# Decoder layer on one core: setup and stage boundaries reordered, routing unrolled with its first two batches rearranged, the experts' first product in three float32r passes

## The chip, the cores and the metric

The kernel runs on one core of one Trainium2 chip, written directly in the engines' instruction queues: TensorE (PE), VectorE (DVE), ScalarE (ACT), GpSimd (POOL) and SyncE (SP), with semaphores between them. The metric is device time in microseconds for one execution; less is better.

## The reference

The input x has 4 batches of 512 rows of 128; a context has 154 rows per batch. Three blocks follow each other, each with a residual sum and a layer norm without gain:

```
x = layernorm(x + self_attention(x))            # 8 heads of 128, 2 latent key/value groups of 32, causal
x = layernorm(x + cross_attention(ctx, x))      # 16 heads of 64, keys = 512 rows of x and 154 of ctx
x = layernorm(x + moe(x))                       # 8 experts, top 2, capacity 640
# moe: logits = x @ w_g; top 2; rank = cumsum over the choices (all first choices, then all second);
#      kept if rank < 640; h = gelu(rows @ c_fc[e]); out = h @ c_proj[e]; weighted by the softmax of the two
```

In the self-attention q = x wq, k = (x wk_down) wk_up, v = (x wv_down) wv_up and the output is multiplied by wo. In the experts c_fc is 128 x 512 and c_proj 512 x 128.

## The kernel before

The program is a sequence of stages. Each stage is a block in which every engine has its own list of instructions; at a block's end all engines wait for each other. An object Count wraps a semaphore: done counts an instruction up, now(i, k) waits for the k-th count of round i, before waits for an earlier round, so that a buffer is free again.

**setup_stage** (from L97). SyncE issues ten loads, six of them counted on one semaphore (L131 to L136: wq, wk_up, wv_up, wo, wk_down, wv_down), then cq, ckv, xall and wg. GpSimd loads batch 0's x into xs (L145) and makes the constants, ident among the last. TensorE waits for 11 constants and all six loads, turns wq and the two up-projections (L184 to L188), then makes the combined weights pa and pv (L191, L194). ScalarE and VectorE split pa and wk_down into a high part of type float32r and a low part, the rest (L223 to L212); VectorE copies pv last (L215).

**self_stage** (from L408). TensorE turns batch 0's xs (L608), ScalarE and VectorE split it (L867, L999), and keys and queries are made of three float32r matmuls each, high by high, high by low and low by high (L598 to L600). 16 pair steps follow. SyncE stores zeros into three buffers in DRAM, then, batch by batch, value chunks from three rotating tiles vout (L571) and x1 (L575). At the end it stores the tails of all four batches, eight transfers (L581), and the last x1 (L586), and waits until all of them have landed. ScalarE ends with the copies of the value tails (L929) and X.row (L388).

**cross_stage** (from L1145). 32 steps, one per batch and pair of heads: TensorE makes maxima, scores and values, ScalarE the exponentials, GpSimd partial sums, VectorE maxima and reciprocals. SyncE loads the value tiles v from DRAM in each second step. At its end TensorE makes batch 0's output projection (L1341), and ScalarE copies it to t1 (L1382).

**close_stage** (from L1418), the routing, batch by batch in a loop over registers. TensorE: back (turn of t1, L1519), project(i + 1) (eight pairs of wout by oall, L1496), place(i - 1) (L1507 to L1513), turn of x2 (L1528), logits (L1533). VectorE: sum and norm (L1626 to L312), place(i - 1) (L1599 to L1620, which gives the slots), then the two best experts and the choice (L1640 to L1651). ScalarE copies between them. At the start TensorE waits until three constants of ScalarE (L1547 to L1549) and one of GpSimd are there. GpSimd scatters rows to their slots in DRAM, eight indirect DMAs per batch (L1688), as soon as a batch's slots and rows are there.

**expert_stage** (from L1728). For each expert TensorE makes h (L1809: four column blocks of two 320-wide fp32 matmuls), turns the next expert's rows (L1800) and makes y (L1822: five tiles, four matmuls each). ScalarE does the gelu (L1840), VectorE copies the turned rows (L1853, L1854) and scales y (L1863), GpSimd scatters y (L1783). **combine_stage** adds both results of a row, norms and stores; nothing of it is changed.

## Time and profile before

| what | us |
|---|---|
| median of three timed runs (959.31 to 963.07) | 962.56 |
| the profiled execution | 960.5 |
| its span, first to last instruction | 958.7 |
| TensorE busy | 828.1 (86%) |
| VectorE busy | 641.0 (67%) |
| GpSimd busy | 521.2 (54%) |
| ScalarE busy | 459.0 (48%) |

The profile is of one execution. Its clock share, PEclk, is the TensorE clock that was granted, as a share of the full speed. Busy shares over the whole span mix stages in which different engines set the pace, so the stages are read one by one.

### The profile page before, as it was taken

Reading aid. Unit: us, or ns where it says so; the run is one execution under the profiler, and the core shown is the slowest. Engines: PE = TensorE matmul, PEld = TensorE weight load, DVE = VectorE, ACT = ScalarE, POOL = GpSimd, SP = SyncE. Lnnn points to the kernel's source line nnn. Section 1 sums busy time; section 2 is a strip of 40 time slices with the busy share of each in tenths; the row PEclk is TensorE's granted clock in tenths of the full one; section 3 lists DMA queues with packets and bytes.
Section 4 is the critical chain, followed back from the end, with each engine's and each line's share of the span. In section 5 each row is a group of like instructions: output and inputs, shape, how many; then the busy total and the mean of one; then the engine's idle time right before and its main releaser. Section 6 shows DMA issues by size and latency. Waiting matters only on the chain. (4 is left out here: it accounts for less than half of the span.)

```text
span 958.7 us, 16610 instructions
## 1 busy us (share of the span) xinstructions
PE 828.1 (86%) x5488; PEld 505.9 (53%) x5488; DVE 641.0 (67%) x1061; ACT 459.0 (48%) x638; POOL 521.2 (54%) x363
## 2 busy tenths in 40 slices
PE   3777898986699999999999999999999988159980
PEld 3545565654456555655565555555555435147860
DVE  1656878676468788878887888788878547412325
ACT  1453656563456555555555565556565513113321
POOL 4121222120087868686868787778777814725452
PEclk9978999998899999999999999999999999569995
DMA  6990122222701110111011001101110010114324
GB/s 207 250 207 17 44 87 75 57 71 77 210 7 56 55 37 18 55 55 32 23 55 55 21 33 55 55 20 35 55 55 9 25 44 26 53 45 131 99 68 131
DMA packets 78394, 64.89 MB, mean 68 GB/s; under 512 B 5138, under 2 KB 66506, under 8 KB 78232
## 3 DMA queue, kind: packets, MB, share of 16 engines
q1 hardware_dynamic: 72632, 57.28, 21.4%
q0 software_dynamic: 3040, 6.11, 2.0%
q10 hardware_dynamic: 2688, 1.05, 0.4%
q8 instruction: 20, 0.33, 0.1%
q14 instruction: 14, 0.11, 0.0%
HBM read 35.59 MB, written 28.33 MB: 67 GB/s over the span
## 5 line engine op out<-in xcount | busy, mean ns | idle before, releaser
L1224 POOL TENSOR_TENSOR psum<-psum,probsx 128x1024 f32<-128x1024 f32 (+1 forms) x128 | 313.5, 2449 | 11.1
L402 DVE TENSOR_REDUCE halves<-mx 128x2 f32<-128x668 f32 x256 | 212.5, 851 | 72.3 <-PE mx L368 69.0
L1354 ACT ACTIVATE probsx<-sc 128x1024 f32<-128x1024 f32 x192 | 196.1, 1025 | 64.7 <-PE sc L1279 55.4
L1299 PE MATMUL sc<-probsx,v 128*64 128x512 f32 x640 | 154.8, 605 | 2.1 <-ACT probsx L1354 1.1
L1224 POOL TENSOR_TENSOR psum<-probsx 128x1024 f32<-128x1024 f32 x32 | 76.7, 2397 | 111.0 <-ACT probsx L1354 111.0
L1392 DVE RECIPROCAL rdenx<-denx 128x512 f32<-128x512 f32 x32 | 107.3, 3353 | 28.5 <-ACT denx L1364 28.5
L516 POOL TENSOR_SCALAR_AFFINE_SELECT probs<-probs 128x256 f32<-128x256 f32 x64 | 25.5, 410 | 138.6 <-ACT probs L895 138.6
L368 PE MATMUL mx<-ks,qs 64*128 64x334 f32 x512 | 84.1, 342 | 7.4 <-ACTq L238 7.4
L1299 PEld LDWEIGHTS sc<-probsx,v 128*64 128x64 f32 x640 | 39.3, 136 | 95.0 <-issue 69.6
L1273 PE MATMUL sc<-qs,ks 64*128 64x512 f32 x384 | 86.2, 441 | 0.4 <-ACT probsx L1354 0.4
L1277 PE MATMUL sc<-qs,ks 64*128 64x512 f32 x384 | 77.0, 392 | 0.0
L1279 PE MATMUL sc<-shift,ones_r 64*128 64x512 f32 x384 | 77.0, 392 | 0.0
L1275 PE MATMUL sc<-qs,ks 64*128 64x512 f32 x384 | 77.0, 392 | 0.0
L368 PEld LDWEIGHTS mx<-ks,qs 64*128 64x128 f32 x512 | 47.7, 187 | 47.6 <-issue 33.0
L388 ACT ACTIVATE shift<-sc 128x512 fp32r<-128x512 f32 x32 | 19.2, 599 | 105.1 <-PE sc L376 105.1
L1783 POOL DMA_INDIRECT yrows<-ye,to x40 | 38.8, 970 | 52.4 <-DVE ye L1863 45.1
L895 ACT ACTIVATE probs<-sc 128x768 f32<-128x768 f32 (+1 forms) x48 | 40.6, 880 | 37.7 <-PE sc L712 37.4
L1023 DVE TENSOR_REDUCE nmax<-mx 128x2 f32<-128x1024 f32 (+1 forms) x64 | 49.8, 821 | 11.7 <-PE mx L666 10.5
L1273 PEld LDWEIGHTS sc<-qs,ks 64*128 64x128 f32 x384 | 37.2, 185 | 25.6 <-ACT probsx L1354 19.1
L1688 POOL DMA_INDIRECT xslots<-rows,slot x32 | 31.2, 975 | 32.8 <-ACT rows L1559 23.2
L1853 DVE COPY xeT<-ps_x 128x512 f32<-128x512 f32 x8 | 5.5, 691 | 57.8 <-PE ps_x L1800 57.8
L1809 PE MATMUL ps_h<-xeT,wf 128*128 128x320 f32 x128 | 39.3, 459 | 3.3 <-ACT oall L1840 2.2
(238 smaller groups left out, 1449.4 us busy)
## 6 DMA issues: line engine op xcount, KB each, us to landing
v<-vals SPq DMA_DIRECT2D x32, 384.0 KB, 3.6
vals<-vout SPq DMA_DIRECT2D x20, 512.0 KB, 3.3
w<-wpair SPq DMA_DIRECT2D x30, 256.0 KB, 3.9
xslots<-empty SPq DMA_DIRECT2D x16, 325.0 KB, 10.3
xe<-xslots SPq DMA_DIRECT2D x8, 325.0 KB, 3.3
yrows<-zero SPq DMA_DIRECT2D x4, 512.0 KB, 5.7
vals<-zero SPq DMA_DIRECT2D x4, 512.0 KB, 6.7
wf<-in_L_ffn_c_fc SPq DMA_DIRECT2D x8, 256.0 KB, 3.7
```

Source lines behind the costliest of these rows:

```text
L368: last = pe.matmul(self.mx[k][:, h, 0:HALF], self.q_hi[s][self.head[h], t * P:(t + 1) * P], self.k_hi[s][self.head[h], k * HALF:(k + 1) * ...
L402: self.maxed.done(dve.tensor_reduce(self.halves[:, k, t, :], self.mx[k][:, :, 0:HALF], AX_X, ALU.max, negate=True))
L895: exp_done.done(act.activation(probs[:, 2 * r:2 * r + 2, at:at + n], sc[j % 2][:, :, 0:n], ACT.Exp, scale=SELF_SCALE))
L1023: maxed.done(dve.tensor_reduce(nmax[:, t, DL:P:2 * DL], mx[i % 2][:, :, at:at + P * (t + 1)], AX_X, ALU.max, negate=True))
L1224: summed.done(pool.tensor_tensor(psum[s][rows, :, :], probs[rows, :, 0, :] if c == 1 else psum[s][rows, :, :], probs[rows, :, c, :], ALU.add))
L1273: pe.matmul(o[:, h, :], k_hi[s][head[h], keys_at], q_hi[s][head[h], :], start=True, stop=False)
L1275: pe.matmul(o[:, h, :], k_hi[s][head[h], keys_at], q_lo[s][head[h], :], start=False, stop=False)
L1277: pe.matmul(o[:, h, :], k_lo[s][head[h], keys_at], q_hi[s][head[h], :], start=False, stop=False)
L1279: last = pe.matmul(o[:, h, :], ones_r[head[h], :], shift[s][head[h], :], start=False, stop=True)
L1299: last = pe.matmul(o_ps[head[h], :], v[s][:, c, head[h]], probs[:, h, c, :], start=(c == 0), stop=(c == FULL - 1))
L1354: expd.done(act.activation(probs[rows, :, c, :], sc[c % 2][rows, :, :], ACT.Exp, scale=CROSS_SCALE))
L1392: recip.done(dve.reciprocal(rden[:], den[:]))
```

## The change

- Setup: four semaphores in place of one; wk_down and wv_down are loaded before wo; GpSimd makes ident first; TensorE waits for two constants and wq, then for the up-projections, turns batch 0's x (class Turned, used by the self stage as well) ahead of the combined weights, and waits for wo only before pv. The splits of wk_down and of x stand before that of pa. The setup uses the same PSUM banks as the stages behind it.
- Self stage: it no longer turns batch 0. Its last stores are shared: SyncE issues the tails of batches 0 and 1, ScalarE the last x1 (ahead of the last value copy) and the tails of batches 2 and 3. Nobody waits for their landing in this block; SyncE waits for it in the second step of the cross stage. x1 and vout lie in common memory now.
- Routing: class Close, no register loop. Batch 1's projection is in two parts, pairs 0 to 4 and pairs 5 to 7, with batch 0's turn between them and batch 0's logits and placing behind them. The later batches keep the order they had. Some tiles lie in vout's memory. TensorE waits for the constants only before the first placing.
- Experts: weights c_fc and turned rows are split in high and low parts by VectorE, and h is made of three float32r matmuls in place of one in fp32. VectorE's splits for the next expert stand between its five scalings of the present one.

```diff
+            sp.dma_start(wq[:], I["wq"]).then_inc(wq_in, 16)
+            sp.dma_start(wku[:], I["wk_up"]).then_inc(up_in, 16)
+            sp.dma_start(wvu[:], I["wv_up"]).then_inc(up_in, 16)
+            sp.dma_start(wkd[:], I["wk_down"]).then_inc(down_in, 16)
+            sp.dma_start(C["wvd"][:], I["wv_down"]).then_inc(down_in, 16)
+            sp.dma_start(wo[:], I["wo"].rearrange("(h p) n -> p h n", p=P)).then_inc(wo_in, 16)
...
+            pool.memset(C["ident"][:], 0.0).then_inc(consts, 1)
+            pool.wait_ge(consts, 1)
+            pool.affine_select(out=C["ident"][:], in_=C["ident"][:], compare_op=ALU.not_equal, fill=1.0, base=0,
+                               pattern=[[-1, P]], channel_multiplier=1).then_inc(consts, 1)
...
-            pe.wait_ge(consts, 11)
-            pe.wait_ge(loaded_self, 16 * 6)
+            pe.wait_ge(consts, 2)
+            pe.wait_ge(wq_in, 16)
             for h in range(HS):
                 t = pe.transpose(pq[h // 4][:, h % 4, :], wq[:, h * D:(h + 1) * D], C["ident"][:])
                 if h % 4 == 3:
                     t.then_inc(turned, 1)
+            pe.wait_ge(up_in, 32)
             pe.transpose(pu[:, 0, :], wku[:], C["ident"][0:DL, 0:DL])
             pe.transpose(pu[:, 1, :], wvu[:], C["ident"][0:DL, 0:DL]).then_inc(turned, 1)
+            first.turn(pe, C["xs"], C["ident"])
             pe.wait_ge(copied, 3)
             for h in range(HS):
                 t = pe.matmul(pa[:, h, :], wqT[:, h, :], upT[:, 0, :], start=True, stop=True)
             t.then_inc(combined, 1)
+            pe.wait_ge(wo_in, 16)
             for h in range(HS):
                 t = pe.matmul(pv[DL * (h % REP):DL * (h % REP) + DL, h // REP, :], upT[:, 1, :], wo[:, h, :],
                               start=True, stop=True)
@@ -202,15 +209,16 @@
                 dve.tensor_copy(wqT[:, 4 * k:4 * k + 4, :], pq[k][:]).then_inc(copied, 1)
...
+            first.low(dve)
+            dve.wait_ge(down_in, 32)
+            for c in range(4):
+                dve.wait_ge(down_high, 1 + c)
+                dve.tensor_tensor(C["wk_lo"][:, :, c * DL:(c + 1) * DL], wkd[:].rearrange("p (g l) -> p g l", l=DL),
+                                  f(C["wk_hi"][:, :, c * DL:(c + 1) * DL]), ALU.subtract).then_inc(low, 1)
             dve.wait_ge(combined, 1)
-            dve.wait_ge(loaded_self, 16 * 6)
             for c in range(2):
                 dve.wait_ge(high, 2)
                 dve.tensor_tensor(twice(C["aq_lo"], c), pa[:], f(twice(C["aq_hi"], c)), ALU.subtract).then_inc(low, 1)
-            for c in range(4):
-                dve.wait_ge(high, 3 + c)
...
+            act.wait_ge(down_in, 32)
+            for c in range(4):
+                act.activation(C["wk_hi"][:, :, c * DL:(c + 1) * DL],
+                               wkd[:].rearrange("p (g l) -> p g l", l=DL), ACT.Copy).then_inc(down_high, 1)
+            first.high(act)
             act.wait_ge(combined, 1)
             for c in range(2):
                 act.activation(twice(C["aq_hi"], c), pa[:], ACT.Copy).then_inc(high, 1)
-            act.wait_ge(loaded_self, 16 * 6)
-            for c in range(4):
-                act.activation(C["wk_hi"][:, :, c * DL:(c + 1) * DL],
-                               wkd[:].rearrange("p (g l) -> p g l", l=DL), ACT.Copy).then_inc(high, 1)
...
+class Turned:
...
+    def turn(self, pe, xs, ident, b=0):
+        pe.wait_ge(self.x_in, 16 * b + 16)
+        for t in range(NT):
+            last = pe.transpose(self.ps[:, t * P:(t + 1) * P], xs[:, t, :], ident[:])
+        self.turned.done(last)
+    def high(self, act, b=0):
+        self.turned.now(act, b, 1)
+        self.high_done.done(act.activation(self.hi[:], self.ps, ACT.Copy))
+    def low(self, dve, b=0):
+        self.high_done.now(dve, b, 1)
+        self.low_done.done(dve.tensor_tensor(self.lo[:], self.ps, f(self.hi[:]), ALU.subtract))
+        self.kept.done(dve.tensor_copy(self.xT[:], self.ps))
 
 
 class Cross:
...
+        def keep_tail(eng, b):
+            for x in range(2):
+                eng.dma_start(C["vals"][b].rearrange("(s x) p k c -> x s p k c", x=2)[x, :, x * DH:x * DH + TAIL, FULL, :]
+                              .rearrange("s p c -> p s c"),
+                              vout[TAIL * b:TAIL * (b + 1), B * FULL % VOUTS, :].rearrange("p (s x c) -> p x s c", x=2, c=P)[:, x, :, :]
+                              ).then_inc(tail_kept[min(b, 1)], 16)
...
-            n = B * FULL
             v_out.now(sp, B, 2)
             sp.wait_ge(stored, 16 * SETUP_STORES)
-            for b in range(B):
-                for x in range(2):
-                    sp.dma_start(C["vals"][b].rearrange("(s x) p k c -> x s p k c", x=2)[x, :, x * DH:x * DH + TAIL, FULL, :]
-                                 .rearrange("s p c -> p s c"),
-                                 vout[TAIL * b:TAIL * (b + 1), n % VOUTS, :].rearrange("p (s x c) -> p x s c", x=2, c=P)[:, x, :, :]
-                                 ).then_inc(v_kept[n % VOUTS], 16)
-            x1_done.now(sp, B - 1, NT)
-            sp.dma_start(C["x1all"][:, B - 1, :, :], x1[:]).then_inc(x1_kept.sem, 16)
-
-            sp.wait_ge(stored, 16 * SETUP_STORES)
-            x1_kept.now(sp, B - 1, 16)
-            for k in range(VOUTS):
-                sp.wait_ge(v_kept[k], 16 * (len(range(k, B * FULL, VOUTS)) + (2 * B if k == n % VOUTS else 0)))
+            for b in range(2):
+                keep_tail(sp, b)
 
...
+            x1_done.now(act, B - 1, NT)
+            act.dma_start(C["x1all"][:, B - 1, :, :], x1[:]).then_inc(x1_kept.sem, 16)
             values_out(B, (0,), B * TAIL)
             X.row(act, 0, 0)
+            v_out.now(act, B, 2)
+            for b in range(2, B):
+                keep_tail(act, b)
 
...
+                    if first:
+                        for k in range(VOUTS):
+                            sp.wait_ge(C["v_kept"][k], 16 * len(range(k, B * FULL, VOUTS)))
+                        sp.wait_ge(C["tail_kept"][0], 32)
                     for x in range(2):
                         sp.dma_start(v[x][:].rearrange("p k c -> p (k c)"),
                                      C["vals"].rearrange("b s p k c -> (b s) p (k c)")[bass.ds(j - 1 + x, 1)]
                                      .rearrange("s p c -> p (s c)")).then_inc(v_in[x], 16)
+                    if first:
+                        sp.wait_ge(C["tail_kept"][1], 32 * (B - 1))
+                        sp.wait_ge(C["x1_kept"], 16 * B)
...
+    def project(self, pe, i, pairs=range(PAIRS)):
+        if 0 in pairs:
+            self.t1_done.before(pe, i, 1)
+        for s in pairs:
+            last = pe.matmul(self.out_ps, self.C["wout"][:, s, :], self.C["oall"][:, i * PAIRS + s, :],
+                             start=(s == 0), stop=(s == PAIRS - 1))
+        if PAIRS - 1 in pairs:
+            self.out_done.done(last)
...
+            K.credit_pe(pe)
+            pe.sem_inc(K.out_done.sem, 1)
+            K.back(pe, 0)
+            K.project(pe, 1, range(0, 5))
+            K.turn(pe, 0)
+            K.project(pe, 1, range(5, PAIRS))
+            K.logits(pe, 0)
+            pe.wait_ge(K.cleared, 4)
+            K.places_of(pe, 0)
+            for i in range(1, B):
+                K.back(pe, i)
+                if i + 1 < B:
+                    K.project(pe, i + 1)
+                if i > 1:
+                    K.places_of(pe, i - 1)
+                K.turn(pe, i)
+                K.logits(pe, i)
+            K.places_of(pe, B - 1)
 
...
+            K.constants_act(act)
+            K.turned_out(act, 0)
+            K.projected(act, 1)
+            K.logits_out(act, 0)
+            K.keep(act, 0, 0)
+            K.keep(act, 0, 1)
+            K.weights_exp(act, 0)
+            K.carried(act, 0)
+            for i in range(1, B):
+                if i + 1 < B:
+                    K.projected(act, i + 1)
+                if i > 1:
+                    K.carried(act, i - 1)
+                K.turned_out(act, i)
+                K.keep(act, i, 0)
+                K.logits_out(act, i)
+                K.keep(act, i, 1)
+                K.weights_exp(act, i)
 
         @block.vector
...
+            K.normalise(dve, 0)
+            K.choose(dve, 0)
+            K.place(dve, 0)
+            for i in range(1, B):
+                K.normalise(dve, i)
+                if i > 1:
+                    K.place(dve, i - 1)
+                K.choose(dve, i)
+            K.place(dve, B - 1)
+            K.counted.now(dve, B - 1, 1)
...
-                        ins = pe.matmul(ps_h[c % 2][:, k, 0:N2], wf[s][:, c * P:(c + 1) * P], xeT[s][:, k * N2:(k + 1) * N2],
-                                        start=True, stop=True)
+                        out, cols, rows = ps_h[c % 2][:, k, 0:N2], slice(c * P, (c + 1) * P), slice(k * N2, (k + 1) * N2)
+                        pe.matmul(out, wf_hi[s][:, cols], xeT_hi[s][:, rows], start=True, stop=False)
+                        pe.matmul(out, wf_hi[s][:, cols], xeT_lo[s][:, rows], start=False, stop=False)
+                        ins = pe.matmul(out, wf_lo[s][:, cols], xeT_hi[s][:, rows], start=False, stop=True)
...
-            def rows(e, s):
+            def weights_high(s, i, e):
+                dve.wait_ge(w_in[s], 32 * (i + 1))
+                h_done.before(dve, e, FC, 2)
+                wf_high.done(dve.tensor_copy(wf_hi[s][:], wf[s][:]))
+            def weights_low(s, e):
+                wf_high.now(dve, e, 1)
+                wf_low.done(dve.tensor_tensor(wf_lo[s][:], wf[s][:], f(wf_hi[s][:]), ALU.subtract))
+            def rows_high(e, s):
                 turned.now(dve, e, 1)
-                xeT_done.done(dve.tensor_copy(xeT[s][:, 0:T], ps_x[:, 0, :]))
-                xeT_done.done(dve.tensor_copy(xeT[s][:, T:CAP], ps_x[:, 1, 0:CAP - T]))
+                h_done.before(dve, e, FC, 2)
+                xe_high.done(dve.tensor_copy(xeT_hi[s][:, 0:T], ps_x[:, 0, :]))
+                xe_high.done(dve.tensor_copy(xeT_hi[s][:, T:CAP], ps_x[:, 1, 0:CAP - T]))
+            def rows_low(e, s):
+                xe_high.now(dve, e, 1)
+                xe_low.done(dve.tensor_tensor(xeT_lo[s][:, 0:T], ps_x[:, 0, :], f(xeT_hi[s][:, 0:T]), ALU.subtract))
+                xe_high.now(dve, e, 2)
+                xe_low.done(dve.tensor_tensor(xeT_lo[s][:, T:CAP], ps_x[:, 1, 0:CAP - T], f(xeT_hi[s][:, T:CAP]), ALU.subtract))
+            def weigh(e, s, t):
+                y_done.now(dve, e, t + 1)
+                y_out.done(dve.tensor_scalar(ye[s][:, t, :], ps_y[t % 2][:, t // 2, :], xe[s][:, t, D:D + 1], None, ALU.mult))
 
             def expert(e, s, i, last=False):
-                if not last:
-                    rows(e + 1, 1 - s)
                 y_kept.before(dve, e, 1, 2)
                 y_out.done(dve.tensor_copy(to[s][:], xe[s][:, :, D + 1:ROW].bitcast(U32).rearrange("p n a -> p (n a)")))
-                for t in range(ST):
-                    y_done.now(dve, e, t + 1)
-                    y_out.done(dve.tensor_scalar(ye[s][:, t, :], ps_y[t % 2][:, t // 2, :], xe[s][:, t, D:D + 1], None, ALU.mult))
-
-            rows(0, 0)
+                weigh(e, s, 0)
+                if not last:
+                    rows_high(e + 1, 1 - s)
+                weigh(e, s, 1)
+                if not last:
+                    rows_low(e + 1, 1 - s)
+                weigh(e, s, 2)
+                if not last:
+                    weights_high(1 - s, i + s, e + 1)
+                weigh(e, s, 3)
+                if not last:
+                    weights_low(1 - s, e + 1)
+                weigh(e, s, 4)
+            weights_high(0, 0, 0)
+            rows_high(0, 0)
+            weights_low(0, 0)
+            rows_low(0, 0)
             turns(dve, expert)
 
 
@@ -1956,6 +2059,11 @@
     C["kv_hi"], C["kv_lo"] = m.split("kvall", [P, B, KEYS_E])
     C["w"] = [m.sb(f"w{s}", [P, 2, 2, P], F32R) for s in range(2)]
     C["w_first"] = m.sem("w_first")
+    C["x1"] = m.sb("x1", [P, NT, D])
+    C["vout"] = m.sb("vout", [P, VOUTS, HX * DH])
+    C["x1_kept"] = m.sem("x1_kept")
+    C["v_kept"] = [m.sem(f"v_kept{k}") for k in range(VOUTS)]
+    C["tail_kept"] = [m.sem(f"tail_kept{k}") for k in range(2)]
```

## Rows read from the trace of the kernel before

**Rows 1.** Table of stages: stretch, length, busy per engine, PEclk, DMA share, GB/s.
```profile
258.00:778.00 520.00, 516.12 (x3338) 288.26 (x3338) 410.01 (x419) 293.32 (x348) 390.52 (x161) 1.00 0.12 41
...
867.00:887.00 20.00, 18.91 (x124) 15.79 (x123) 5.30 (x16) 6.73 (x10) 9.70 (x10) 1.00 0.37 111
```

**Rows 2.** DMA issues (us to landing); timeline (start, length, engine, line).
```profile
wq<-in_L_attn_wq SPq DMA_DIRECT2D x1, 512.0 KB, 4.0
...
xs<-in_x POOLq DMA_DIRECT2D x1, 256.0 KB, 5.6
...
6.16 7.65 SPq L140 DMA_DIRECT2D wg<-in_L_ffn_w_g  x1
...
10.41 1.94 PE L184 MATMUL pq<-ident,wq 128*128 128x128 f32 x8 [10.41 <-DMA wvd<-in_L_attn_wv_down]
...
13.27 3.62 PE L191 MATMUL pa<-upT,wqT 128*128 128x32 f32 x16 [0.56 <-DVE upT L204]
...
18.93 0.42 DVE L215 COPY bo<-pv 128x256 f32<-128x256 f32 x1
...
20.42 1.09 PE L608 MATMUL mx<-ident,xs 128*128 128x128 f32 x4 [2.52 <-PEq L99]
...
22.99 0.80 PE L598 MATMUL mx<-xTs_hi,wk_hi 128*128 128x512 f32 x1 [1.49 <-DVE xTs_lo L999]
```

**Rows 3.** Timeline and one DMA issue, self- to cross-attention.
```profile
250.61 0.59 ACT L388 ACTIVATE shift<-sc 128x512 fp32r<-128x512 f32 x1
...
250.74 3.40 SPq L581 DMA_DIRECT2D vals<-vout  x8
...
254.18 0.47 SPq L586 DMA_DIRECT2D x1all<-x  x1
...
257.95 0.93 PE L368 MATMUL mx<-ks,qs 64*128 64x334 f32 x4 [7.44 <-ACTq L238]
...
267.82 2.79 PE L1299 MATMUL sc<-probsx,v 128*64 128x512 f32 x12 [1.08 <-ACT probsx L1354]
...
x1all<-x SPq DMA_DIRECT2D x1, 256.0 KB, 2.6
```

**Rows 4.** Timeline of the routing stage.
```profile
779.51 0.80 PE L1519 MATMUL cps<-ident,t 128*128 128x128 f32 x4 [2.90 <-ACT each L1549]
...
784.68 1.12 DVE L312 TENSOR_SCALAR x<-yc,mv_x,root_x 128x128 f32<-128x128 f32 x4
...
788.54 0.60 PE L1528 MATMUL cps<-ident,x 128*128 128x128 f32 x4
...
792.88 0.22 DVE L1651 TENSOR_TENSOR choice<-topf,expert 128x64 bf16<-128x64 f32 x1
...
801.83 1.08 POOL L1688 DMA_INDIRECT xslots<-rows,slot  x1 [23.15 <-ACT rows L1559]
...
809.05 0.21 DVE L1599 TENSOR_TENSOR placed<-place_ps,choice 128x64 f32<-128x64 f32 x1
...
811.03 0.17 DVE L1620 SCALAR_TENSOR_TENSOR slot<-overc,slotfc 128x8 f32 x1
...
841.73 0.97 POOL L1688 DMA_INDIRECT xslots<-rows,slot  x1 [0.30 <-issue]
```

**Rows 5.** Chain of waits; timeline; group with mean ns; timeline.
```profile
877.74 4.47 PE ps_y L1822 x40
...
882.21 4.38 PE ps_h L1809 x16
...
225.44 0.31 PE L352 MATMUL mx<-kvall_hi,w 128*128 128x334 f32 x1
...
225.59 0.32 PE L353 MATMUL mx<-kvall_lo,w 128*128 128x334 f32 x1
...
L1087 DVE TENSOR_TENSOR kvall_lo<-kvf,kvall_hi 128x512 fp32r<-128x512 f32 x4 | 2.8, 694 | 0.6 <-ACT kvall_hi L920 0.6
...
820.43 0.36 DVE L1611 TENSOR_SCALAR denr<-e 128x4 f32<-128x4 f32 x1
```

500 lines of the change are left out of this document (238 added, 262 removed).

## Prediction

> **What bounds the kernel now.** I read the table of stages first, then each boundary in order of time, then the rows of the two stages whose arithmetic or order changes. The cross-attention stage, 258 to 778 us, is 520 of the 958.7 us, and TensorE is busy for 516 of them at the full granted clock [rows 1]. The change leaves its loop body alone, so this block can only move as a whole. What is left to win lies in front of it, between stages and behind it, and there four different things set the end:
>
> - Before self-attention, a serial chain: TensorE starts at 10.41 us when the last of six weight loads lands, and the first self-attention matmul starts at 22.99 [rows 2].
> - Between self- and cross-attention, stores: ScalarE's last work ends at 251.2 and TensorE starts again at 257.95; in between SyncE issues nine stores and waits for the last to land [rows 3].
> - In the routing stage, GpSimd: 32 scatters issued one after another from 801.83 to 841.73, (841.73 - 801.83) / 31 = 1.29 us each, while TensorE and VectorE have time over after the first batch [rows 4].
> - In the expert stage, TensorE: 4.38 us for the first product, 4.47 for the second, and the five turns between them [rows 5].
>
> **Setup (removes a wait for four loads, moves batch 0's turn forward).** wq is the first issue of SyncE, at 0.8 us, and lands 4.0 us later, at 4.8; xs is the first of GpSimd, at 1.35, and lands 5.6 later, at 6.95 [rows 2]. TensorE needs only wq and two constants, and GpSimd now makes these first. I run the old durations from 4.9: turns of wq 1.94, turns of the two up-projections about 0.4, turn of x 1.09 (it was 20.42), 3.62 for the product pa [rows 2]: 4.9 + 1.94 + 0.4 + 1.09 + 3.62 = 12.0. VectorE's three copies fit beside the turn of x. From the end of pa (16.89) to the end of the last copy (19.35) it was 2.46 us; the splits of wk leave this tail (their inputs now land before wo's), so I take 1.85: the stage's work ends at 13.85. SyncE is a second bound: it is held in the issue of its last load until 6.16 + 7.65 = 13.81 [rows 2], and the loads have the same bytes. The stage ends at 13.85 instead of 19.35, -5.5 us. Then TensorE took 1.07 us from there to its first instruction (20.42), and 2.57 more to 22.99 for turn, split and their waits. The turn is done by then, so its first matmul comes at 13.85 + 1.07 = 14.9: **-8.1 us**. Ends: -5.5 if TensorE still waits for x or a split after the boundary, -9.1 if the copies and the shorter tail leave only half of the 1.07. The zero stores of SyncE start earlier by the same 5.5 us, so no store is closer to its reader than before.
>
> **Boundary to cross-attention.** Tail stores cost 3.40 / 8 = 0.43 us of issue each, and the x1 store lands 2.6 us after 254.18, at 256.8; the boundary opens there and TensorE starts at 257.95, 1.15 us later [rows 3]. Now SyncE issues four tail stores, 250.74 to 252.5, and ends. ScalarE issues the x1 store before its last value copy (0.47 us, hidden by the wait for that copy's matmuls, or at most 0.5 on the path), then the row copy to 251.2, then four tail stores: 251.2 + 4 x 0.45 = 253.0 to 253.2. Nothing of ScalarE is queued behind them but the boundary. 256.8 - 253.2 = **-3.6 us** (ends -3.0 and -4.4: ScalarE's issue at 0.6, or at 0.25). The waits for landing now stand ahead of SyncE's value loads in the second cross step, where they hold up the value loads and the next pair's weights. The values are first read at 267.82, 9.9 us after TensorE's start [rows 3]; stores issued by 253.2 have landed by 256, and a load takes a few us: 3 us in reserve. If that cover is gone, each us late is a us on the path.
>
> **Routing.** It begins about 0.75 us earlier, since TensorE no longer waits until the three constants of ScalarE are done (the wait of 2.90 before 779.51) [rows 4]. For batch 0: the norm's last rows are ready at 784.68 + 1.12 = 785.8, now 785.05; TensorE turned them only at 788.54, behind batch 1's whole projection. Five of its eight pairs take five eighths of 788.54 - 780.3 = 8.2 us, 5.1, or 5.8 as the first ones run at the lower clock, so the turn comes at 785.3. The other three pairs (2.6 us) stand between it and the logits, which come at 788.4, 1.5 us earlier than before. batch 0's choice is ready at 793.1 - 1.5 = 791.6 instead of 793.10, and placing follows at once: 0.6 for the small products and 2.15 on VectorE (809.05 to 811.20) [rows 4]: slots at 794.35, and the first scatter 1 us later, 795.35 instead of 801.83. That is 6.5 us, but it is not the end of the chain. Batch 1's slots are still placed behind batch 2's norm, and batch 0's placing, which was done while TensorE worked on batch 1's logits, now stands ahead of batch 1's norm on VectorE. So batch 1's norm starts at 794.45 instead of 793.18, everything of VectorE behind it moves with it, and batch 1's slots come at 811.20 + 1.3 = 812.5. GpSimd has done batch 0's eight scatters by 795.35 + 8 x 1.29 = 805.7 and idles until 813.4. Before, batch 1's first scatter followed batch 0's eighth at 812.2 with hardly a gap. The remaining 24 scatters are in series, so the last one comes at about 841.73 + 1.0 to 1.3: **+1.0 us** (ends -1.5, if static addresses shorten the unrolled steps by 0.3 each and the first turn comes sooner, and +3, if batch 2 then leaves a gap too).
>
> **Experts.** The first product was 16 passes of 320 columns, 4.38 us. It becomes 24 of the kind that the cross stage runs with 334 columns: 225.59 - 225.44 = 0.15 us each [rows 5]. 24 x 0.148 = 3.55: -0.83 us per expert. The price is on VectorE, which must split weights and rows. During the second product of an expert, counted from its start, tile 0 is ready at 4.47 / 5 = 0.89. From there VectorE runs in its queue: scale 0.28 (1.12 / 4 in [rows 4]), two row copies 0.61 + 0.20, scale 0.28, two subtractions 0.61 + 0.22, scale 0.28, weight copy 0.61, scale 0.28, weight subtraction 0.69: together 4.06 (0.69 is the row with 128x512 [rows 5]; instructions in a row overlap by 0.08, as the four of 0.34 in 1.12 do). Done at 4.95, seen by TensorE at about 5.05. TensorE wants to start the next expert at 4.47: it waits 0.55 to 0.6 us. So the gain is 0.83 - 0.6 = 0.23 for each of experts 1 to 7, -1.6 in all. Ends: no stall, -5.8; no overlap at all between instructions, stall 1.3, +3.3. Expert 0 has nothing to hide the splits behind: 0.61 + 0.61 + 0.22 = 1.4 us ahead of it, of which the cheaper product at the lower clock gives back most: +0.3 (ends -1 and +1.5). The weights for the splits land long before. Sum **-1.3 us**.
>
> By the Trainium skill, "VectorE: DVE Perf Modes", section "Mode 2×_2P — use both read ports for one tensor", a copy with one fp32 source and its destination in SBUF runs at two elements a cycle. The weight copy would be such a one, and the stall 0.27 shorter, an estimate from that page: the stage would give -3.2 instead of -1.3. No row of before has a large copy of this kind, so the sum stays with 0.69.
>
> **Sum.** -8.1 - 3.6 + 1.0 - 1.3 = -12.0. The profiled execution took 960.5 us (span 958.7): 948.5. The three timed runs have their median at 962.56; it and 963.07 lie above the profiled execution's time, 959.31 below. I put the median of after half a microsecond over the sum, at 949.
>
> **Rivals.**
> 1. *The routing gain goes through.* If batch 1's slots were ready before 805, GpSimd would scatter without a gap and end 6.5 us earlier instead of 1.0 later: 941.5. For it: the first slots do come early. Against: the order in which VectorE places batch 1 is unchanged.
> 2. *Setup stays bound by its loads.* If a reordered load that TensorE needs (wo, now sixth) or SyncE's last issue ends late, only the 2.6 us of the turn are won: 949 + 5.5 = 954.5. Against: wo is needed only at 12.
> 3. *VectorE and GpSimd hold each other up in the expert stage.* GpSimd issues five scatters of about 1 us per expert just while VectorE splits. Small VectorE instructions beside a scatter grew from 0.16 to 0.36 [rows 5]: 0.2 each. If both weight instructions waited half a scatter, 0.5 each, the seven experts would cost +7: 956; a whole one, +13.6: 962.6, no change. By the Trainium skill, "SBUF — State Buffer", section "Who interferes with whom", the shared port pair "is an exclusive lock" and the later one waits for the whole instruction. By that rule the case would be the full one; the row shows a fifth of it.
> 4. *TensorE's clock falls in the expert stage (slower).* Granted is 1.00 there, the 2.4 GHz level, with 18.9 of 20 us busy [rows 1]. The change makes TensorE's work shorter (8.6 us per expert) and adds waits. At 1.2 GHz an expert costs 8.6 us more. It decides from one and a half experts at that level; two give 966, the seven about 1009. Against: waits of 0.6 us, and the 1.1 us one in every other expert left the clock at 1.00.
>
> **Chances.** Forecast 0.67 (own range 944 to 953), rival 1 0.08, rival 2 0.08, rival 3 0.13, rival 4 0.04. Runs of this kernel differ by 3.8 us, so 0.5% (4.8 us, 957.8 to 967.4) is about what can be told from no change. Faster: 0.67 + 0.08 + 0.08 and most of rival 3, 0.93; the full price of rival 3, 0.04; slower 0.03. The range for 8 in 10 takes in rival 2, most of rival 3's first half and the upper edge of rival 1: 942.5 to 955.5.
>
> **What would show it.** Setup: the first L598-like matmul near 15 us; wrong if after 17. Boundary: under 4 us between the shift copy of ScalarE and TensorE's first cross matmul. Cross loop: 520 us again. Routing: first scatter near 795, an idle stretch of GpSimd of about 8 us before the ninth, the last near the old distance from the stage's start, plus 1. Experts: an idle TensorE of some 0.6 us before each expert, released by VectorE's weight subtraction, and a first product of 3.6 us. The prediction is wrong if the loads hold up cross step 1, if the ninth scatter comes without a gap, or if the granted clock in the expert stage is below 1.

## The result and the profile after

In six runs the changed kernel takes 953.94 us (median; 952.59 to 955.37) against 959.2 for the kernel before on the same chip (958.84 to 963.07, six runs). The ratio is 0.9932, 95% interval 0.9918 to 0.9946: faster by 0.7%. (The two medians alone give 0.9945, near the interval's upper end: four of the six times of before lie at 958.8 to 959.3, two at 962.6 and 963.1.) The span of its profiled execution, at 955.37 us the slowest of the six, is 953.6 us where it was 958.7, a gain of 5.1. The prediction was 949.0, range 942.5 to 955.5: the time lies in the range, but above the 944 to 953 that the prediction gave to its own account, and of the 12.0 us that the sum had, fewer than half came.

The table of stages, read first: stretch, length, busy time per engine, granted clock, DMA share and GB/s, of the changed kernel.

```profile
247.60:767.60 520.00, 516.30 (x3338) 287.83 (x3338) 409.84 (x419) 293.29 (x348) 390.62 (x161) 1.00 0.12 41
...
781.00:788.00 7.00, 6.35 (x22) 3.80 (x23) 5.28 (x31) 0.42 (x3) 2.09 (x3) 0.53 0.04 13
...
857.00:877.00 20.00, 18.55 (x142) 17.52 (x141) 8.41 (x26) 6.81 (x9) 10.03 (x11) 1.00 0.39 117
```

The first line answers [rows 1]: the cross-attention stage takes 520 us again, and TensorE is busy 516 of them. The whole gain or loss lies outside it. The second line is new. In the middle of the routing stage TensorE was granted only 0.53 of its clock for 7 us.

The timeline of the setup (start, length, engine, line, operation, and in brackets the idle time and what ended it), which answers [rows 2]:

```profile
5.04 1.94 PE L188 MATMUL sc<-ident,wq 128*128 128x128 f32 x8 [5.04 <-POOL upper L159]
...
7.63 1.11 PE L339 MATMUL mx<-ident,xs 128*128 128x128 f32 x4 [0.30 <-DMA xs<-in_x]
...
8.54 3.46 PE L197 MATMUL mx<-upT,wqT 128*128 128x32 f32 x16
...
13.47 0.41 DVE L223 COPY bo<-sc 128x256 f32<-128x256 f32 x1
...
6.91 7.20 SPq L143 DMA_DIRECT2D wg<-in_L_ffn_w_g  x1
...
15.30 0.77 PE L843 MATMUL mx<-xTs_hi,wk_hi 128*128 128x512 f32 x1 [2.29 <-PEq L99]
```

TensorE starts at 5.04 instead of 10.41, batch 0's turn is done beside the setup (7.63), and the last of the stage's engine work ends at 13.47 + 0.41 = 13.88. The first matmul of self-attention stands at 15.30 instead of 22.99: -7.7 us. What ends last now is SyncE, which sits in the issue of its last load until 6.91 + 7.20 = 14.11.

The boundary to cross-attention, which answers [rows 3]:

```profile
243.71 0.59 ACT L425 ACTIVATE shift<-sc 128x512 fp32r<-128x512 f32 x1
...
243.84 2.43 SPq L751 DMA_DIRECT2D vals<-vout  x4
...
243.85 2.48 ACTq L751 DMA_DIRECT2D vals<-vout  x4
...
247.58 0.57 PE L405 MATMUL mx<-ks,qs 64*128 64x334 f32 x4 [3.96 <-ACTq L247]
...
257.55 2.79 PE L1540 MATMUL sc<-probsx,v 128*64 128x512 f32 x12 [1.10 <-ACT probsx L1595]
```

From the end of ScalarE's last row copy (243.71 + 0.59 = 244.30) to TensorE's first matmul of the cross stage it is 3.28 us, where it was 257.95 - 251.20 = 6.75: -3.5 us. The tail stores, issued by two engines at once, took 2.43 / 4 = 0.61 us each on SyncE and 2.48 / 4 = 0.62 on ScalarE, where SyncE alone needed 0.43. The values are first read 257.55 - 247.58 = 9.97 us later, as before (9.87).

The routing stage, which answers [rows 4]. It begins at 767.86 (GpSimd's first memset), 10.2 us sooner than the 778.08 of before.

```profile
774.13 1.12 DVE L321 TENSOR_SCALAR vout<-vout,mv_x,root_x 128x128 f32<-128x128 f32 x4
...
775.30 0.66 PE L550 MATMUL cps<-ident,vout 128*128 128x128 f32 x4 [1.25 <-DVE vout L321]
...
781.65 0.21 PE L566 MATMUL cps<-choice,vout 128*128 128x64 bf16 x1 [2.33 <-issue]
...
783.72 9.25 PE L534 MATMUL cps<-oall,wout 128*128 128x512 f32 x16
...
785.30 1.08 POOL L1752 DMA_INDIRECT xslots<-rows,slot  x1 [16.85 <-DVE slot L658]
...
788.70 1.12 DVE L321 TENSOR_SCALAR vout<-vout,mv_x,root_x 128x128 f32<-128x128 f32 x4
...
792.80 0.60 PE L550 MATMUL cps<-ident,vout 128*128 128x128 f32 x4
...
804.58 0.17 DVE L658 SCALAR_TENSOR_TENSOR slot<-overc,slotfc 128x8 uint32<-128x8 f32 x1
...
805.55 0.97 POOL L1752 DMA_INDIRECT xslots<-rows,slot  x1 [10.20 <-ACT rows L588]
...
834.88 0.97 POOL L1752 DMA_INDIRECT xslots<-rows,slot  x1 [0.30 <-issue]
```

Counted from the stage's beginning, the first scatter (785.30) comes at 17.4 us instead of 23.75, but the last (834.88) at 67.0 instead of 63.65. GpSimd idles 10.20 us ahead of the ninth (805.55). Batch 1's normed rows are ready at 788.70 + 1.12 = 789.82, and TensorE turns them only at 792.80: it is still in batch 2's projection (L534), which took 9.25 us. The same sixteen passes took 7.03 in the kernel before. This projection ran in the stretch at 0.53 of the clock. Just ahead of that, TensorE had stood for 2.33 us, from 779.32 to 781.65, waiting for batch 0's choice.

The expert stage, which answers [rows 5]: the first product of expert 0, and then expert 1 from its first product to that of expert 2.

```profile
844.53 0.63 PE L1880 MATMUL ps_h<-xeT_hi,wf_hi 128*128 128x320 f32 x1 [2.57 <-DVE xeT_lo L1942]
...
857.86 0.41 PE L1880 MATMUL ps_h<-xeT_hi,wf_hi 128*128 128x320 f32 x1
...
859.13 1.50 ACT L1912 ACTIVATE oall<-ps_h 128x640 f32<-128x640 f32 x2 [6.16 <-PE ps_h L1882]
...
859.57 0.31 PE L1882 MATMUL ps_h<-xeT_hi,wf_lo 128*128 128x320 f32 x1
...
859.88 0.42 PE L1880 MATMUL ps_h<-xeT_hi,wf_hi 128*128 128x320 f32 x1
...
861.76 0.71 PE L1869 MATMUL ps_x<-ident,xe 128*128 128x128 f32 x5
...
862.31 4.77 PE L1894 MATMUL ps_y<-wp,oall 128*128 128x128 f32 x40
...
865.77 0.42 DVE L1926 CAST wf_hi<-wf 128x512 fp32r<-128x512 f32 x1
...
866.37 0.69 DVE L1930 TENSOR_TENSOR wf_lo<-wf,wf_hi 128x512 fp32r<-128x512 f32 x1
...
867.21 0.41 PE L1880 MATMUL ps_h<-xeT_hi,wf_hi 128*128 128x320 f32 x1
```

The first product takes 861.76 - 857.86 = 3.90 us instead of 4.38. From the start of the second product to the next expert it takes 867.21 - 862.31 = 4.90 instead of 4.47, since TensorE waits for VectorE's weight subtraction (866.37 + 0.69 = 867.06). So the period of an expert is 9.35 us where it was 9.40: the two effects cancel.

Expert 0 is slower than before: from the turn of its rows to its second product it takes 853.06 - 840.64 = 12.42 us where it was 10.04. Of these +2.4 us, 1.5 lie ahead of the first product (844.53 - 840.64 = 3.89 instead of 2.40), and 0.9 in it, 8.53 us to the second product instead of 7.64, although it is the cheaper form. The clock goes with the second part. First the stretch from the start of its first product in the changed kernel, then that of the kernel before:

```profile
844.50:852.70 8.20, 7.60 (x28) 7.16 (x29) 0.00 (x0) 3.72 (x5) 0.00 (x0) 0.50 0.00 0
```

```profile
849.90:855.00 5.10, 5.07 (x9) 2.96 (x10) 0.00 (x0) 2.45 (x3) 0.00 (x0) 0.51 0.00 0
```

The lower of the two clock levels (0.50, 1.2 GHz) lasted 8.5 us from the start of this product, until 853.0 and so past its last matmul, and 5.0 us in the kernel before.

The difference of the two traces, put together (each number is a shift against before, worked out from the rows above and those of before):

| part | predicted | measured |
|---|---|---|
| setup, to the first self-attention matmul | -8.1 | -7.7 |
| rest of self-attention | 0 | +0.8 |
| boundary | -3.6 | -3.5 |
| cross-attention | 0 | +0.1 |
| routing, to the last scatter | +1.0 | +3.4 |
| expert stage | -1.3 | +1.8 |
| combination | 0 | 0 |
| sum | -12.0 | -5.1 |

The routing and the experts miss their terms by 2.4 and 3.1 us. The +0.8 is -0.5 up to 225 us, and +1.3 in the last 19 us of self-attention (225.3 to 244.3), which were granted 0.74 of the clock on average, the same work before 0.80.

### The profile page after: what moved, and what is told of

Read it like the earlier page. It is cut to its first block and busy times, and to the rows that moved or that the text cites. A ratio compares the mean times of both kernels' runs of the same rounds, so it can differ in the third digit from the quotient of the medians.

```text
span 953.6 us, 16692 instructions
## 1 busy us (share of the span) xinstructions
PE 828.1 (87%) x5552; PEld 514.7 (54%) x5552; DVE 652.3 (68%) x1093; ACT 458.7 (48%) x638; POOL 522.2 (55%) x363
## 5 line engine op out<-in xcount | busy, mean ns | idle before, releaser
L1465 POOL TENSOR_TENSOR psum<-probsx 128x1024 f32<-128x1024 f32 x32 | 76.8, 2399 | 111.0 <-ACT probsx L1595 111.0
L1258 DVE TENSOR_REDUCE nmax<-mx 128x2 f32<-128x1024 f32 (+1 forms) x64 | 49.8, 821 | 11.6 <-PE mx L907 10.4
L1752 POOL DMA_INDIRECT xslots<-rows,slot x32 | 31.2, 975 | 36.2 <-DVE slot L658 16.9
L1946 DVE TENSOR_SCALAR ye<-ps_y,xe 128x128 f32<-128x128 f32 x40 | 13.9, 348 | 50.5 <-PE ps_y L1894 50.1
L1520 PEld LDWEIGHTS sc<-shift,ones_r 64*128 64x128 f32 x384 | 37.3, 185 | 7.5
```

The source lines that it names most:

```text
L1258: maxed.done(dve.tensor_reduce(nmax[:, t, DL:P:2 * DL], mx[i % 2][:, :, at:at + P * (t + 1)], AX_X, ALU.max, negate=True))
L1465: summed.done(pool.tensor_tensor(psum[s][rows, :, :], probs[rows, :, 0, :] if c == 1 else psum[s][rows, :, :], probs[rows, :, c, :], ALU.add))
L1520: last = pe.matmul(o[:, h, :], ones_r[head[h], :], shift[s][head[h], :], start=False, stop=True)
L1752: pool.indirect_dma_start(C["xslots"], bass.IndirectOffsetOnAxis(ap=C["slot"][:, k, t:t + 1], axis=0), C["rows"][:, k, t, :], None, bounds ...
```

## The experiments

Thirteen traces, twelve of them of experiments, carry the same front (setup, self-attention, boundary). This table is read from their timelines. "Start" is the beginning of the routing stage; the scatters are counted from it; "experts" is the time from the first turn of expert 0's rows to the start of the last expert's second product. The ratio is to the kernel before on the same chip.

| kernel | ratio, 95% interval | span | start | scatters 1, 9, 32 | experts |
|---|---|---|---|---|---|
| before | | 958.7 | 778.1 | 23.8, 34.1, 63.7 | 77.7 |
| changed | 0.9932 (0.9918 to 0.9946) | 953.6 | 767.9 | 17.4, 37.7, 67.0 | 79.4 |
| c_experts_before | 0.9899 (0.9883 to 0.9914) | 947.8 | 765.2 | 17.3, 36.5, 65.8 | 77.5 |
| c_routing_before | 0.9855 (0.9834 to 0.9876) | 945.4 | 766.0 | 23.2, 33.6, 63.0 | 77.4 |
| b_setup_boundary | 0.9868 (0.9850 to 0.9887) | 948.7 | 768.4 | 23.2, 33.6, 63.0 | 78.0 |
| x_splits_sooner | 0.9900 (0.9881 to 0.9919) | 949.3 | 767.9 | 17.4, 36.5, 65.8 | 76.8 |
| r_pairs | 0.9976 (0.9964 to 0.9988) | 956.9 | 766.3 | 16.9, 38.1, 71.5 | 80.0 |
| f_choice | 0.9908 (0.9894 to 0.9921) | 950.0 | 767.5 | 17.2, 34.6, 64.0 | 79.3 |
| f_wait | 0.9914 (0.9895 to 0.9932) | 952.9 | 768.8 | 17.4, 36.5, 65.9 | 79.1 |
| r_two_banks | 0.9874 (0.9860 to 0.9889) | 944.9 | 764.4 | 16.6, 31.1, 61.6 | 80.0 |
| z_old_order | 0.9853 (0.9839 to 0.9867) | 944.2 | 765.3 | 23.2, 33.6, 63.0 | 77.0 |
| g_half_gelu | 0.9890 (0.9872 to 0.9908) | 948.5 | 767.3 | 17.4, 36.5, 65.8 | 76.4 |
| z_two_banks | 0.9799 (0.9784 to 0.9815) | 939.6 | 766.2 | 15.6, 30.0, 60.5 | 73.7 |
| z_unrolled | 0.9797 (0.9784 to 0.9811) | 937.9 | 767.5 | 15.5, 30.0, 60.5 | 70.0 |

The column of starts is a warning. It varies by 4.4 us between kernels whose code is identical up to there (764.4 to 768.8). So a difference of spans below that says little, and the two columns on the right, which leave the front out, are read instead.

### The parts taken back

**c_experts_before**: the expert stage of the kernel before in the changed kernel.

```diff
-pe.matmul(out, wf_hi[s][:, cols], xeT_hi[s][:, rows], start=True, stop=False)
-pe.matmul(out, wf_hi[s][:, cols], xeT_lo[s][:, rows], start=False, stop=False)
-ins = pe.matmul(out, wf_lo[s][:, cols], xeT_hi[s][:, rows], start=False, stop=True)
+ins = pe.matmul(out, wf[s][:, c * P:(c + 1) * P], xeT[s][:, k * N2:(k + 1) * N2], start=True, stop=True)
```

> The changed kernel with the expert stage of the kernel before (first product in fp32, no splits); all else changed. Theory A (the splits pay back almost nothing per expert, since ScalarE's Gelu now holds the first product and VectorE's weight split holds the next expert, and expert 0 pays the splits in full): the product of an expert takes 4.4 us again and its period stays 9.4; the wait from the turn of expert 0's rows to its first product falls from 3.9 to 2.4 us; the span falls from 953.6 to about 951.9. Theory B (the first product in parts is worth its 0.83 us per expert and the loss is all in the slow clock of expert 0, which the routing sets): the span rises to 955 or more.

Measured: the experts take 77.5 us instead of 79.4, the period is 9.40 again, and expert 0's first product starts 2.4 us after the turn. Theory A holds: beside this routing the new expert stage costs 1.9 us. Part of it is the clock, which rose 2.9 us after the start of expert 0's first product in this trace, and 8.5 us after it in the changed kernel's. The span fell by more (5.8) because the front was 2.7 sooner and the scatters ended 1.2 sooner in that execution.

**c_routing_before**: the order of the kernel before on three engines.

```diff
-            K.back(pe, 0)
-            K.project(pe, 1, range(0, 5))
-            K.turn(pe, 0)
-            K.project(pe, 1, range(5, PAIRS))
-            K.logits(pe, 0)
-            pe.wait_ge(K.cleared, 4)
-            K.places_of(pe, 0)
-            for i in range(1, B):
+            for i in range(B):
                 K.back(pe, i)
                 if i + 1 < B:
                     K.project(pe, i + 1)
-                if i > 1:
+                if i == 1:
+                    pe.wait_ge(K.cleared, 4)
+                if i:
                     K.places_of(pe, i - 1)
                 K.turn(pe, i)
...
-            K.normalise(dve, 0)
-            K.choose(dve, 0)
-            K.place(dve, 0)
-            for i in range(1, B):
+            for i in range(B):
                 K.normalise(dve, i)
-                if i > 1:
+                if i:
                     K.place(dve, i - 1)
                 K.choose(dve, i)
```

> The changed kernel with the routing stage in the order of the kernel before on TensorE, ScalarE and VectorE (batch 1's projection whole, batch 0's rows placed behind batch 1's norm); all else changed. Theory A (the new order brings batch 0's scatters 6.3 us forward but makes the end of the scatters 3.4 us later, GpSimd idle for 10 us ahead of the ninth): first scatter about 23.8 us after the stage begins, last scatter at 63.7 instead of 67.0, span about 950.2. Theory B (the scatters' end doesn't bind, or TensorE's clock in the expert stage moves with it): span within 1 us of 953.6.

Measured: first scatter at 23.2, ninth at 33.6, last at 63.0, span 945.4. Theory A holds for the scatters (4.1 us sooner than in the changed kernel). Another 2.0 us came in the expert stage, which was not edited, all of them ahead of expert 0's second product: the clock rose 4.2 us after the start of its first product instead of 8.5.

**b_setup_boundary**: both taken back, so that setup, boundary and the unrolled routing code are left.

> The changed kernel with routing order and expert stage as in the kernel before, so that of the change only the setup, the boundary between the attention stages and the unrolled routing code are left. If the front of the kernel gives 11.4 us (the nine traces with it show the cross attention starting 9.3 to 13.7 us sooner, 11.6 on average) and the other two parts of the change cost 3.4 and 1.7, the span is 946 to 949, faster than the changed kernel's 953.6. If the gain of the front is given back elsewhere, it is above 950.

Measured: 0.9868, span 948.7. It is faster than the changed kernel by 0.0064 of 960 us, about 6 us, so routing order and expert form together cost about that. Taken one at a time they do not: against this kernel the expert form alone (c_routing_before) stands at -1.2 us with overlapping intervals, the routing order alone (c_experts_before) at +3.0. One and the other add up to +1.8, and the changed kernel has +6.1. Of the missing 4 us the traces place 2.5 in expert 0: the expert stage in its old form takes 78.0 us behind the old routing order and 77.5 behind the new one, in its new form 77.4 and 79.4, and the difference goes with the clock there. The rest is not explained.

### The routing

**f_choice**: TensorE does useless work in two of its pauses.

```diff
+            def fill(n):
+                for _ in range(n):
+                    pe.matmul(spare_ps, C["wout"][:, 0, :], C["oall"][:, 0, :], start=True, stop=True)
...
             K.project(pe, 1, range(0, 5))
+            fill(1)
             K.turn(pe, 0)
             K.project(pe, 1, range(5, PAIRS))
             K.logits(pe, 0)
+            fill(2)
```

> The changed kernel with three matmul pairs that do nothing useful (product of one projection weight block and one tile into a spare bank): one (0.87 us) ahead of the turn of batch 0's rows, two (1.74 us) behind batch 0's logits, so in the 1.25 and 2.25 us in which TensorE stood. Theory A (TensorE's pause ahead of the choice is what brought the lower clock on and made batch 2's projection 9.25 us instead of 7.0): the projection takes 7.0 us, no low clock near 781 to 788, the ninth scatter and all later ones 2.0 to 2.4 us sooner relative to the stage's start (last at about 64.8 instead of 67.0), span 951.5. Theory B (the low clock comes at such a moment whatever TensorE does, or the time does not depend on it): the projection above 8.5 us, last scatter within 0.7 us of 67.0.

The timeline of f_choice, batch 2's projection and the ninth scatter:

```profile
782.40 7.03 PE L534 MATMUL cps<-oall,wout 128*128 128x512 f32 x16
...
802.01 0.97 POOL L1760 DMA_INDIRECT xslots<-rows,slot  x1 [7.37 <-DVE slot L658]
```

Theory A holds. With nothing else changed, batch 2's projection takes 7.03 us instead of 9.25, the granted clock from 781 to 788 is 1.00, and the last scatter comes at 64.0 us: 0.3 later than in the kernel before, where the prediction had 1.0. So what the routing cost beyond its term was the lower clock that came with TensorE's pauses. The second pause, ahead of placement, is the one that counts: five traces leave it unfilled (the changed kernel, c_experts_before, x_splits_sooner, f_wait and g_half_gelu; in the last four the first one is missing), and in all five the lower level begins in it or within 1.5 us of its end. In the eight traces of this document, that of the kernel before among them, in which TensorE stands at most 0.74 us at a time between its first matmul of the stage and the ninth scatter, no stretch at the lower level begins between the stage's first 2 us and the ninth scatter. The fourteenth is r_pairs, below.

**r_pairs**: TensorE does six of eight pairs ahead of the turn and the other two behind the logits, for every batch.

```diff
+            for i in range(B):
                 if i + 1 < B:
...
+                    K.project(pe, i + 1, range(0, 6))
                 K.turn(pe, i)
                 K.logits(pe, i)
+                if i + 1 < B:
+                    K.project(pe, i + 1, range(6, PAIRS))
+                if i == 0:
+                    pe.wait_ge(K.cleared, 4)
+                    K.places_of(pe, i)
+                if i + 1 < B:
+                    K.back(pe, i + 1)
+                if i:
+                    K.places_of(pe, i)
```

> The changed kernel with another order in the routing stage: six of eight pairs of each projection ahead of the turn, the other two behind the logits, in the time in which TensorE waits for the choice; VectorE as in the changed kernel. Theory A (the turns and the choice wait for TensorE's projection, which ran at the lower clock because TensorE had stood for the choice): first scatter 1 to 2 us sooner, the projection of batch 2 back at about 7 us, ninth scatter about 4 us sooner, last scatter 4 to 5 us sooner, span about 949. Theory B (batch 1's slots come late because VectorE does batch 2's norm ahead of them, whatever TensorE's order): ninth scatter at most 1.5 us sooner relative to the first, span 951 to 953; the lower clock then appears all the same.

The timeline of r_pairs at batch 1's turn, and the granted clock behind it:

```profile
787.81 0.66 PE L550 MATMUL cps<-ident,vout 128*128 128x128 f32 x4 [1.81 <-DVE vout L321]
...
787.80:802.00 14.20, 12.82 (x38) 7.33 (x39) 6.42 (x40) 3.26 (x13) 4.27 (x5) 0.53 0.07 23
```

Both theories missed: the last scatter came at 71.5, later than in any other run. Theory B had the lower clock, but not its price. TensorE had done its six pairs and stood 1.81 us for VectorE's norm. From there it was granted 0.53 for 14.2 us, in the middle of its work. The order came out 4.5 us later than that of the changed kernel. At half the clock 12.5 us of busy TensorE cost up to 6 us (an estimate from this row), so the clock alone can account for it; that the pause of 1.81 us brought it on is likely, but no run fills that pause.

**r_two_banks**: real work in every pause. Projections go into two banks in turn, so that the next one can start ahead of the copy of the last; VectorE's norm of the next batch is cut in three (moments, roots, scaling), laid around choice and placement.

```diff
+            K.project(pe, 1, range(0, 6))
             K.turn(pe, 0)
+            K.project(pe, 1, range(6, 7))
             K.logits(pe, 0)
+            K.project(pe, 1, range(7, PAIRS))
+            K.project(pe, 2, range(0, 1))
             K.places_of(pe, 0)
...
+                K.moments(dve, i + 1)
                 K.choose(dve, i)
+                K.roots(dve, i + 1)
                 K.place(dve, i)
+                K.apply(dve, i + 1)
```

> The changed kernel with the routing stage rearranged so that TensorE has real work in each pause: projections into two banks in turn, two pairs of the next projections in the wait for batch 0's choice, three in that for batch 1's; VectorE does the moments of the next batch's norm ahead of a choice, its roots ahead of the placement, its scaling behind it. Theory A (batch 1's slots are late because TensorE pauses and VectorE does a whole norm ahead of them): first scatter at 16 us after the stage's start, ninth at 31 instead of 37.7, last at 60 to 61.5 instead of 67.0, span 947 to 948. Theory B (TensorE's clock still falls in this stage and holds everything, as with the other split of the projection): last scatter later than 65, span above 952.

The ninth scatter of r_two_banks:

```profile
795.50 0.97 POOL L1775 DMA_INDIRECT xslots<-rows,slot  x1 [4.39 <-DVE slot L664]
```

Theory A holds: the ninth at 31.1, the last at 61.6, 5.4 us sooner than in the changed kernel and 2.1 sooner than before. GpSimd still idles 4.39 and 1.48 us ahead of batches 1 and 2, released by VectorE's slots both times.

### The experts

**x_splits_sooner**: another order for VectorE.

```diff
             def expert(e, s, i, last=False):
+                if not last:
+                    rows_high(e + 1, 1 - s)
...
                 weigh(e, s, 0)
                 if not last:
-                    rows_high(e + 1, 1 - s)
+                    rows_low(e + 1, 1 - s)
                 weigh(e, s, 1)
                 if not last:
-                    rows_low(e + 1, 1 - s)
+                    weights_high(1 - s, i + s, e + 1)
                 weigh(e, s, 2)
                 if not last:
-                    weights_high(1 - s, i + s, e + 1)
+                    weights_low(1 - s, e + 1)
                 weigh(e, s, 3)
-                if not last:
-                    weights_low(1 - s, e + 1)
                 weigh(e, s, 4)
 
             weights_high(0, 0, 0)
+            weights_low(0, 0)
             rows_high(0, 0)
-            weights_low(0, 0)
             rows_low(0, 0)
```

> The changed kernel with VectorE's splits in another order: the rows' high part ahead of the first output row of an expert, the weights' split one output row sooner; for expert 0 the weights' split ahead of the rows'. Theory A (TensorE stands about 0.43 us before each of experts 1 to 7 for VectorE's weight subtraction, because VectorE idles until the first output row): the stall goes, the period falls from 9.35 to 8.9 us, expert 0's first product starts 0.7 us sooner, span about 950. Theory B (VectorE is simply full in the output rows, or something else holds TensorE there): the period stays 9.35 and the span within 0.7 of 953.6.

One expert of it, from the start of the second product to the next expert:

```profile
870.42 4.69 PE L1894 MATMUL ps_y<-wp,oall 128*128 128x128 f32 x40
...
873.57 0.68 DVE L1930 TENSOR_TENSOR wf_lo<-wf,wf_hi 128x512 fp32r<-128x512 f32 x1
...
874.86 0.39 PE L1880 MATMUL ps_h<-xeT_hi,wf_hi 128*128 128x320 f32 x1
```

874.86 - 870.42 = 4.44 us, the 4.47 of the kernel before: the stall is gone, and the subtraction ends 0.6 us ahead of its reader. Expert 0's first product starts 0.6 us sooner behind the turn (3.29 instead of 3.89). Theory A holds in kind. The stage gained 2.6 us of the 3.7 expected; 0.57 of the rest is the turn of the last expert's rows, which then waited for their load: the next thing that is late.

**g_half_gelu**: ScalarE's Gelu over 320 of an expert's 640 rows; the other half of the hidden values is left as it was.

```diff
-act.activation(hT[:, c, :].rearrange("p (k n) -> p k n", k=2), ps_h[c % 2][:, :, 0:N2], ACT.Gelu)
+act.activation(hT[:, c, 0:N2], ps_h[c % 2][:, 0, 0:N2], ACT.Gelu)
```

> The changed kernel with ScalarE's Gelu over only 320 of the 640 rows of an expert (the other half of the hidden values is left as it was, so that part of the computation is left out). Theory A (in experts 1 to 7 the first product takes 3.90 us and not 24 x 0.147 = 3.53 because the third chunk waits for ScalarE's Gelu of the first chunk to free its bank): the product takes 3.5 us and the 0.37 us before its third chunk go. Theory B (the wait is TensorE's own, a change of bank or weights): it stays at 3.9. The span is 2.5 to 5 us shorter by A, of which the Gelu of the last chunk ahead of the second product may be a part.

The last matmul of the second chunk and the first of the third, in expert 1:

```profile
855.91 0.31 PE L1882 MATMUL ps_h<-xeT_hi,wf_lo 128*128 128x320 f32 x1
...
856.05 0.31 PE L1880 MATMUL ps_h<-xeT_hi,wf_hi 128*128 128x320 f32 x1
```

0.14 us apart, where the changed kernel has 859.88 - 859.57 = 0.31 for the same two. The product takes 3.63 us. So of the 0.37 us over 24 x 0.147, 0.27 are ScalarE's Gelu and its wait; 0.10 remain at the product's start. Theory A holds, with a smaller share.

### The clock ahead of the experts, and a better kernel

**f_wait**: 18 filling pairs behind the last placement, while TensorE waits for the scatters.

```diff
             K.places_of(pe, B - 1)
+            fill(18)
```

> The changed kernel with 18 such pairs behind the last placement, in the 20.4 us in which TensorE waits for the scatters. Theory A (expert 0 pays the lower clock: 7.5 us for its first product where the later experts take 3.9): TensorE is at its full clock when the rows arrive, the turn of the rows takes 0.7 instead of 1.4 us, the first product of expert 0 about 4.4 (with the table load), span 3.5 to 4 us shorter, about 950. Theory B (expert 0 is held by VectorE's splits and ScalarE's table load, the clock matters little): span at most 1 us shorter. If the filling runs past the rows' arrival, the turn starts late by what it overruns.

Two stretches of f_wait: the turn of the rows, and the first product of expert 0.

```profile
838.00:842.00 4.00, 0.95 (x6) 0.53 (x5) 1.19 (x3) 0.00 (x0) 0.00 (x0) 1.00 0.61 166
...
842.00:852.00 10.00, 7.67 (x28) 7.24 (x29) 1.60 (x5) 3.79 (x5) 0.00 (x0) 0.51 0.00 0
```

The filling worked and was in vain. The clock was 1.00 when the rows came, and the turn took 0.77 us instead of 1.33. But TensorE then waited 2.56 us for VectorE's splits, and from 842 on it was granted half again: expert 0's product still took 7.5 us. Neither theory foresaw it.

**z_old_order**: the old routing order, the sooner splits and the 18 pairs.

> The changed kernel with three things: the routing in the order of the kernel before, VectorE's splits in the expert stage in the sooner order, and the 18 filling pairs behind the last placement. If the effects seen or expected alone add up (old order 3.4 sooner and 1.5 in expert 0's clock, splits 2.6, filling 2 to 3.5), the span is 941 to 943 against 945.4 with the old order alone. If filling and old order draw on the same low clock of expert 0, 943 to 944. It would then be faster than both kernels in any case; above 945.4 the splits or the filling cost.

Measured: 0.9853, span 944.2, within noise of c_routing_before (0.9855). The experts take 77.0 against 77.4: in the timed runs the splits and the filling bring nothing that can be told, since expert 0 lost the clock in the wait behind its turn as in f_wait.

**z_two_banks**: r_two_banks, the sooner splits, 16 pairs behind the last placement and two behind the turn of expert 0's rows.

```diff
             turn_rows(0, 0, 0)
+            for _ in range(2):
+                pe.matmul(ps_y[0].rearrange("p n d -> p (n d)"), C["wout"][:, 0, :], C["oall"][:, 0, :], start=True, stop=True)
             turns(pe, expert)
```

> The changed kernel with the routing that keeps TensorE at real work (projections into two banks, VectorE's norm in parts), VectorE's splits in the sooner order, 16 filling pairs behind the last placement and two behind the turn of expert 0's rows. If the pause of 2 us behind that turn is what lowered the clock for expert 0 although TensorE had been filled until shortly before, the first product of expert 0 now takes about 4.4 us instead of 7.5 and the span is 939 to 941. If the clock falls all the same there, 941.5 to 943.5 (the sum of the two orders alone: 944.9 less 1.5 to 2.5).

Expert 0 in z_two_banks: the turn of its rows, the two filling pairs, its first product, the third chunk, and the table of the stretch.

```profile
832.56 0.74 PE L1899 MATMUL ps_x<-ident,xe 128*128 128x128 f32 x5 [0.90 <-DMA xe<-xslots]
...
833.13 1.88 PE L1930 MATMUL ps_y<-oall,wout 128*128 128x512 f32 x4
...
835.49 0.41 PE L1910 MATMUL ps_h<-xeT_hi,wf_hi 128*128 128x320 f32 x1 [0.47 <-DVE xeT_lo L1974]
...
838.79 0.41 PE L1910 MATMUL ps_h<-xeT_hi,wf_hi 128*128 128x320 f32 x1 [1.29 <-ACT oall L1944]
...
831.00:841.00 10.00, 7.34 (x39) 5.14 (x38) 2.71 (x6) 3.44 (x5) 0.00 (x0) 1.00 0.20 59
```

The longest pause ahead of the product is now 0.90 us, the clock stays at 1.00, and the product takes 840.66 - 835.49 = 5.2 us instead of 7.5 (1.29 of it waits for ScalarE's table load). The ratio is 0.9799: 2.0% faster than the kernel before, 1.3% faster than the changed one.

**z_unrolled**: the same with the expert loop written out.

```diff
-            with eng.Fori(0, E // 2 - 1) as i:
-                body(2 * i, 0, i)
-                body(2 * i + 1, 1, i)
-            body(E - 2, 0, E // 2 - 1)
-            body(E - 1, 1, E // 2 - 1, last=True)
+            for e in range(E):
+                body(e, e % 2, e // 2, last=e == E - 1)
```

> The best kernel so far (routing in two banks, sooner splits, filling) with the expert loop written out on every engine. In all traces every second expert (0, 2, 4, 6: where a turn of the loop begins) has a period 1.3 to 1.4 us longer than its neighbours, with ScalarE's Gelu held at the first chunk. Theory A (ScalarE loads its function table anew at each turn of the loop): with the loop written out three of these go, span 3.5 to 4 us below 939.6, about 936. Theory B (the extra time belongs to that expert's loads or buffers): the periods stay, the span within 1 us of 939.6.

ScalarE's groups (count, busy time, mean ns, idle before) from 830 us on, first in z_two_banks, then in z_unrolled:

```profile
L1944 ACT ACT_TABLE_LOAD x3 | 3.8, 1283 | 34.9 <-PE ps_h L1912 34.9
```

```profile
L1941 ACT ACT_TABLE_LOAD x1 | 1.3, 1283 | 19.6 <-PEq L247 19.6
```

The table loads fall from three to one, the experts take 70.0 us instead of 73.7, as theory A has it. The timed ratio hardly moves (0.9797 against 0.9799; 3.6 us would be 0.0037, and each interval reaches 0.0015 to either side). In the trace itself 0.6 us are given back behind the last expert's second product (34.0 us to the end instead of 33.4), and the routing began 1.2 later. Where the rest of the gain is in the timed runs stays open: nothing here tells it apart from the variation of the front.

## Why the prediction was right and wrong

**Setup: right.** -7.7 for -8.1. The stage's work ends at 13.88 for 13.85 predicted. The bound put second, SyncE's last issue, ended at 14.11 for 13.81 and was the later of the two: that is most of the 0.4 us by which the first matmul came later (15.30 for 14.9).

**Boundary: right, with some luck.** -3.5 for -3.6, and the value loads were not late. But each of ScalarE's four tail stores cost 0.62 us of issue, not 0.45, and what made up for it is that their issue began at 243.85, 0.45 us before the row copy ended; the prediction had it behind the copy. Over all thirteen traces with the new front the first cross-attention matmul comes at 244.2 to 248.7 us, 246.6 on average, against 257.95: -11.4 us, where the two terms had -11.7. That the changed kernel's own trace has -10.4 goes with the lower clock at the end of self-attention (the +1.3 above). What places these stretches was not settled. They fall in every trace, in self-attention, but not at the same work.

**Routing: the failed step.** First scatter predicted 6.5 us sooner, came 6.3 sooner; GpSimd idle 8 us ahead of the ninth, was 10.2; last +1.0, was +3.4. The step that failed is "everything of VectorE behind it moves with it": it let batch 1 go by VectorE alone and took TensorE's work at its old durations. Batch 1's norm did start as predicted (784.33, 16.5 us after the stage's beginning, where it was 15.1). But TensorE stood 1.25 and 2.33 us in the new order, the lower clock followed, batch 2's projection took 9.25 us, and batch 1's turn waited 3.0 us for it. f_choice fills the pauses and gets +0.3. (In the four other traces with this order of TensorE and without filling in the pauses, the projection took 8.73 us and the last scatter came at 65.8 to 65.9, so +2.2 is as typical as +3.4.)

**Experts: three terms mis-sized.** First product: 3.55 us predicted, 3.90 measured. The passes are as fast as said (0.147), but a faster product no longer covers ScalarE's Gelu of the first chunk (0.27), and 0.10 goes at the start. Stall for the weight subtraction: 0.55 to 0.6 predicted, 4.90 - 4.47 = 0.43 measured (0.33 to 0.53 over the seven). From expert 0's second product to the last expert's it is 67.00 us instead of 67.63: -0.6 where the prediction had -1.6. Expert 0: +0.3 predicted, +2.4 measured, of which 1.5 are the splits ahead of its product (1.4 predicted). That the cheaper product at the lower clock "gives back most" failed: it took 0.9 us more, and the clock rose 8.5 us after its start instead of 5.0. With the old routing order the same code had the rise after 4.2 (c_routing_before, expert 0 2.0 us shorter), and with the clock at 1.00 throughout it took 5.71 us to the second product instead of 8.53 (z_two_banks). Why it rose then and not earlier is not shown.

**The rule on copies.** The weight copy (128x512, SBUF to SBUF) took 0.42 us where the copies out of PSUM with as many elements take 0.68:

```profile
863.67 0.68 DVE L1935 CAST xeT_hi<-ps_x 128x512 fp32r<-128x512 f32 x1
```

By the Trainium skill, "VectorE: DVE Perf Modes", section "Mode 2×_2P — use both read ports for one tensor", such a copy runs at two elements a cycle; the trace agrees, and the stall is shorter by about half of what that gave.

**The rivals.** The first did not occur: batch 1's slots were not early. The second did not either: the weights were there in time, and the turn of x waited 0.30 us for its load. The third is refuted by durations: the subtraction of the weights (866.37, 0.69 us) lay beside a scatter of GpSimd (0.97 us from 866.09) from start to end, and took what the other subtractions of that size take (0.68 to 0.69). The weight copies kept their 0.42 us as well. What hold-up there is falls on GpSimd:

```profile
856.66 1.14 POOL L1852 DMA_INDIRECT yrows<-ye,to  x1 [0.31 <-DVE ye L1946]
...
866.09 0.97 POOL L1852 DMA_INDIRECT yrows<-ye,to  x1 [4.47 <-DVE ye L1946]
```

The first of these scatters starts 0.13 us behind the start of a weight copy (L1926, from 856.53) and takes 1.14 us. In the changed kernel five scatters start 0.10 to 0.13 us behind such a copy and take 1.14 to 1.16; those that touch none take 0.97. They are not on the path. The Trainium skill, "SBUF — State Buffer", section "Who interferes with whom", has an exclusive lock of the port pair that VectorE and GpSimd share, for a whole instruction. The longer scatters agree with it in kind. The other way round it was not seen: in z_two_banks four weight copies start 0.08 to 0.10 us behind the start of a scatter and still take 0.42, and in r_two_banks one that starts 0.61 us into a scatter takes 0.61.

The fourth named the right mechanism in the wrong place: the clock stayed at 1.00 among the experts in spite of the stalls, as the prediction said, but the lower clock behind the pauses that the new order made in the routing cost 3.0 us against f_choice (1.9 in the four other traces with that order), and in expert 0 the lower level, which the kernel before has too, lasted 3.5 us longer.

**The range.** It held the time by its width and not by its reasons: 953.94 lies in the part above 953 that had been added for rivals 2 and 3, and neither occurred.

So the size was off because the sum gave each edit the durations of the old trace, and took a pause of TensorE as free where another engine set the end.

## What to carry to other kernels

Where an edit makes TensorE pause for two microseconds in front of its own long work, reckon with the lower clock for what follows, and put real work (or filling) in the pause; f_choice got 3 us of the scatters' end back with three useless products. When a matmul is made cheaper, look for the next engine that takes its output: here the Gelu and the split took back about nine tenths of the 0.83 us per expert (0.63 us in all are left over seven experts). And read differences of a few microseconds from the stage concerned, counted from its own start, as the front of this kernel varied by 4 us between traces of the same code.

## What the hardware showed that was not expected

- Pauses and the clock: behind pauses of 1.81 us (r_pairs), 2.33 (changed kernel), and 2.25 and 2.56 with a turn between them (f_wait) the granted clock went to its lower level; behind pauses of 0.5 (f_choice) and 0.9, 0.5 and 1.3 (z_two_banks) it stayed at the upper one. It is not a law of these runs: the stage's first pause, 2.7 to 2.9 us, was followed by the lower level in ten of the fourteen traces, and not in the changed kernel's, f_choice's, z_two_banks' and z_unrolled's.
- Filling 18 us of a wait of 20 was of no use with a wait of 2.6 us behind it (f_wait).
- A scatter that GpSimd issued 0.10 to 0.13 us behind the start of a 0.42 us copy of VectorE from SBUF to SBUF took 1.14 to 1.16 us instead of 0.97; the copy was not held up.
- ScalarE's table load of 1.28 us came back at each turn of the loop over experts: three loads with the loop, one without.
